# Moving ScalarE's decays, a group's norm and a weight split in a fused four-layer kernel

### What is the reference?

```python
x = x + _layernorm(_L0_attn_ref(_layernorm(x), W_q, W_k, W_v, W_o))   # 16 heads of 64, causal, with carried states S, C
x = x + _layernorm(_L0_ffn_ref(_layernorm(x), router_w, ...))         # 8 experts, 2 chosen by token, and 2 shared ones
x = x + _layernorm(_L1_attn_ref(_layernorm(x), A_log, W_delta, ...))  # selective scan, 16 states for each feature
x = x + _layernorm(_L1_ffn_ref(_layernorm(x), Wr, W1, b1, W2, b2))    # 2 of 8 experts, chosen once for all tokens
```

```python
# first layer, by token
S_K = S_K + k_t[..., :, None] * k_t[..., None, :]
C_QV = C_QV + q_t[..., :, None] * v_t[..., None, :]
# third layer, by token
decay = jnp.exp(d_t[:, :, None] * A)
h = h * decay + (d_t * x_t)[:, :, None] * b_t[:, None, :]
y = jnp.einsum('bdn,bn->bd', h, c_t)
```

### What was edited?

ScalarE's `behind(0)` stands behind the copies of keys and of turned weights (and behind the group's normed rows and `scan_input` in a preparing slot) in place of standing ahead of them; the last slot's branch keeps its order. VectorE does a group's norm without a pause in its program ahead of the slot's state sum and the row's norm, and GpSimd's powers follow that order. The expert weights are split in slots 1 and 2, five experts in each.

```diff
-SPLIT_IN = {1: range(0, 4), 2: range(4, 7), 3: range(7, NE)}
+SPLIT_IN = {1: range(0, 5), 2: range(5, NE)}
...
                 if g is not None:
                     result_rstd(g)
+                if g is not None:
+                    next_rstd(g)
                 if t >= 0:
                     row_rstd(t)
-                if g is not None:
-                    next_rstd(g)
...
                 copy("q0", q_T[odd][:, 0:W])
                 copy("q1", q_T[odd][:, W:2 * W])
-                behind(0)
                 copy("k0", k_tok[:, 0:W])
                 copy("k1", k_tok[:, W:2 * W])
                 if prepared is not None:
...
                     copy("wt1", w_tok[:, W:2 * W])
                 if prepared is not None:
                     scan_input(prepared)
+                behind(0)
                 copy("v0", v_tok[odd][:, 0:W])
                 copy("v1", v_tok[odd][:, W:2 * W])
                 behind(1)
...
                 if prepared is not None:
                     group_start(prepared)
+                    group_sum(prepared)
+                    group_end(prepared)
                 if not first and not last:
                     added("s", S_sb)
                 if t >= 0:
                     row_start(t)
-                if prepared is not None:
-                    group_sum(prepared)
-                if prepared is not None:
-                    group_end(prepared)
```

### What does the profiler show before the change?

The page is one execution under the profiler, slowest core; times in us unless marked ns, Lnnn a source line. Parts: engine busy times, 40 slices in busy tenths (PEclk is TensorE's granted clock), DMA queues, the critical chain, the costliest instruction groups (busy, mean ns, idle before and its releaser), DMA issues. The chain is left out here.

```text
span 782.6 us, 18007 instructions
## 1 busy us (share of the span) xinstructions
PE 656.2 (84%) x6992; PEld 575.5 (74%) x6992; DVE 510.6 (65%) x1343; ACT 350.3 (45%) x803; POOL 316.7 (40%) x312
## 2 busy tenths in 40 slices
PE   5999799899799979997999799979986946553994
PEld 4898798799589958995899589958985834442773
DVE  6468464575566556765676567565775799466896
ACT  2533335354545454445444554455335264362451
POOL 3032201350664066406640664166316256331764
PEclk9999899999999999998999999999997977755998
DMA  9300001240224032402240233033205206001000
GB/s 318 98 15 15 2 1 31 72 119 2 55 81 111 2 71 78 99 3 77 72 99 1 77 85 86 2 98 77 73 3 166 78 18 199 0 1 54 1 28 27
DMA packets 35130, 48.86 MB, mean 62 GB/s; under 512 B 3811, under 2 KB 16741, under 8 KB 34661
## 3 DMA queue, kind: packets, MB, share of 16 engines
q1 hardware_dynamic: 35044, 47.71, 22.1%
HBM read 42.20 MB, written 1.31 MB: 56 GB/s over the span
## 5 line engine op out<-in xcount | busy, mean ns | idle before, releaser
L1260 ACT ACTIVATE arena<-bank 128x512 f32<-128x512 f32 x222 | 122.3, 598 | 82.4 <-PE bank L812 33.9
L1340 ACT ACTIVATE arena<-bank 128x256 f32<-128x256 f32 x160 | 61.3, 383 | 134.0 <-PE bank L1032 134.0
L1030 PE MATMUL bank<-arena_r,weights_r 128*128 128x256 f32 x320 | 99.1, 310 | 12.1 <-DVE arena L1681 5.8
L1681 DVE TENSOR_TENSOR arena<-bank,arena 128x256 f32<-128x256 f32 x160 | 67.1, 423 | 53.2 <-ACT arena L1340 52.4
L1701 DVE TENSOR_TENSOR arena<-bank,mask 128x512 f32<-128x512 f32 x128 | 79.3, 680 | 19.9 <-PE bank L869 14.6
L1032 PE MATMUL bank<-arena_r,weights_r 128*128 128x256 f32 x320 | 92.2, 288 | 0.0
L1031 PE MATMUL bank<-arena_r,weights_r 128*128 128x256 f32 x320 | 92.1, 288 | 0.0
L1204 ACT ACTIVATE bank<-delta,negA 128x256 f32<-128x256 f32 x128 | 55.7, 476 | 77.6 <-DVE hs L1564 62.7
L1010 PE MATMUL bank<-w2T,arena 128*128 128x128 f32 x640 | 85.3, 276 | 0.3
L611 POOL TENSOR_TENSOR r_rstd<-r_var,neg_half 128x2 f32<-128x2 f32 (+1 forms) x16 | 14.4, 899 | 171.8 <-DVE r_var L1506 171.4
L1711 DVE TENSOR_TENSOR arena<-bank,arena 128x512 f32<-128x512 f32 x28 | 19.4, 691 | 93.1 <-PE bank L826 93.1
(11 more groups left out here) (206 smaller groups left out, 1408.5 us busy)
## 6 DMA issues: line engine op xcount, KB each, us to landing
bc_ring<-bc_rows SPq DMA_DIRECT2D x48, 512.0 KB, 5.0
arena<-bc_rows SPq DMA_DIRECT2D x16, 512.0 KB, 10.6
arena<-arena SPq DMA_DIRECT2D x32, 128.0 KB, 5.0
x<-x_dram SPq DMA_DIRECT2D x4, 256.0 KB, 7.9
weights<-w1T_dram SPq DMA_DIRECT2D x1, 1024.0 KB, 5.7
weights<-w3T_dram SPq DMA_DIRECT2D x1, 1024.0 KB, 8.0
w2T<-w2T_dram SPq DMA_DIRECT2D x1, 1024.0 KB, 10.2
arena<-W_dram SPq DMA_DIRECT2D x4, 256.0 KB, 2.8
```

The costliest lines, as they stand in the source:

```text
L1030: pe.matmul(ab, w_hi[:, e, part_m], xg_hi, start=True, stop=False)
L1260: act.activation(dst, bank[bank_of(job)][:], ACT.Copy).then_inc(drained[bank_of(job)], 1)
L1340: act.activation(sil[:, m, :], bank[2 * m][:, 0:G], ACT.Silu).then_inc(sil_ready, 1)
L1681: dve.tensor_tensor(hid[:, i % 2, m, :], bank[2 * m + 1][:, 0:G], sil[:, m, :], ALU.mult)\
```

### What were the times without the change?

| | us |
|---|---|
| median of three runs (782.02 to 783.31) | 783.15 |
| the profiled execution | 784.41 |
| its span | 782.6 |
| TensorE busy | 656.2 |
| VectorE busy | 510.6 |
| ScalarE busy | 350.3 |
| GpSimd busy | 316.7 |

### What happened to the run time?

Run time went down by 4.1%.

| | before | after |
|---|---|---|
| median, us | 782.59 (4 runs, 780.76 to 783.31) | 749.81 (4 runs, 747.83 to 751.87) |
| the profiled execution, us | 784.41 | 751.87 |
| its span, us | 782.6 | 750.1 |
| TensorE busy, us | 656.2 | 645.3 |

The ratio is 0.9585, with a 95% interval of 0.9549 to 0.9620: 32.8 us less. The instructions are the same 18007.

A forecast was written before the change was run, and what follows sets the result against it. TensorE was taken to set the pace in the attention slots, its few waits being what could return. 7 (odd slots) + 23 (even slots) + 2 (slot 3) = 32 us off 783.15 gave 751 us, range 741 to 765.

The forecast's parts named there:

- Odd slots, 7 us forecast: Six odd slots with scan steps: TensorE's second value projection waits 1.40 us for a bank; 1.1 us a slot returns, 7 us.
- The discount for a row norm that would become tight: Odd slots: 1.1 us a slot taken from a 1.40 us wait, since ScalarE's row norm then becomes tight.
- Even slots, 23 us forecast: Five even slots with steps: TensorE's 4.08 us wait for normed rows and most of its slow stretch go; 4.7 us each.
- the slow stretch behind it: Even slots, after TensorE's wait for normed rows: eight transposes take 1.97 us that took 1.05 before the wait; most goes.
- a new wait of the delta product: Even slots: the delta product then waits for ScalarE's copy of the B and C rows, behind the moved decays.
- The split in two slots, 2 us forecast: Slot 3: the first expert group's 4.59 us wait goes; more parts in slot 2 push VectorE about 2 us later; net 2.
- slot 4 under 1 us: Slot 4, which has no scan steps, was to give under 1 us.
- The way it could have been slower: Third scan about 5 us later behind moved decays holds score masks, over 2 us in each of eleven slots: 795 us.

### Why was the prediction right, and where its terms were off?

The forecast was 751 us (741 to 765); 749.81 us was measured. The main cause is that ScalarE works in order: waiting for VectorE's first scan of a slot, it held back copies that TensorE needed. With the decays put behind those copies alone, the kernel took 761.24 us against 782.41, 21 of the 33 us. Most of the rest came with the group's norm in one go, as the split of the weights alone changed nothing that can be measured.

*Odd slots, 7 us forecast.* TensorE stood 1.40 us in such a slot for a bank that ScalarE empties, and 1.1 us of it were expected back. The trace shows 9.06 us over six slots, about 1.5 us in each: the wait went whole. The discount for a row norm that would become tight was too large; that norm costs TensorE 0.19 us.

*Even slots, 23 us forecast.* TensorE's wait for a group's normed rows and most of the slow stretch behind it were to go, less a new wait of the delta product: 4.7 us in each of five slots. The trace shows 19.88 us, 4.0 in each. The mechanism held. In the slot that was read, the 4.08 us wait fell to 0.58 us; the granted clock in the stretch behind it rose from 0.54 to 1.00, so eight transposes took 1.09 us and not 1.97; and the delta product waits 0.81 us for a copy, as forecast. The clock agrees with what the Trainium skill says ("TensorE: Matmul & The Clock Gate", Part 1: The HAM clock gate), that the engine's default is the throttled clock and activity releases it.

Two things in the size were off. First, the 4.7 us came from one slot, and that was the slowest of the five: it gave 4.74 us, the others 3.45 to 4.07. From the group's transposes to the end of the delta product it had taken 6.61 us, the others 5.35 to 5.74, as their clock was low for a smaller part of it. So the others had less to give back.

Second, the sum lacked a new wait of 0.72 us in each even slot. GpSimd computes the power that a row's norm needs late in its chain (346.58 us in the slot that was read). VectorE's bias from it then ran beside GpSimd's next multiply and took 1.23 us; ScalarE stood 2.53 us at that norm, and the copies of attention outputs behind it came too late for TensorE's last scores. With the decays moved alone, this wait stood in just the two even slots in which the bias was that slow, and was at most 0.15 us in the three in which it took 0.16 us. The tight row norm had been foreseen in the odd slots, where it cost next to nothing, and not in the even ones. With that norm put behind the copies the wait was gone, whether the bias was slow or not; the kernel took 745.91 us, and the even slots gave 4.9 us each.

*The group's norm in one go.* Alone it took the kernel to 772.04 us: masks and first scan come earlier, and with them all that ScalarE did behind that scan; but the large wait stayed, at 3.36 us. The two parts overlap: alone they give 14.30 and 10.52 us in the even slots, together 19.88. With the row norm out of the way the whole gives 24.32, nearly their sum of 24.82, which suggests that most of what was lost between them is that one wait. It isn't shown, as the decays alone had that wait too in two slots, and were not run without it.

*The split in two slots, 2 us forecast with slot 4 under 1 us.* The 4.59 us wait of the first expert group went, and with the slow TensorE behind it (a granted clock of 0.50) slot 4 gained 6.67 us; but slot 3 lost 4.92 us. Two more parts were sized at 2 us on VectorE; its ten casts took 5.86 us where six had taken 2.91, so 2.95 us, and the wait that grew to 4.86 us left TensorE slow behind it, which the sum had not counted there. From slot 3 through slot 4 the trace gains 1.75 us (6.67 - 4.92). The split alone measured 781.56 us, a ratio of 0.9992 (0.9976 to 1.0008): no measurable difference, and at most 1.9 us, so the 2 us are not borne out.

*The way it could have been slower.* The forecast named as the danger a third scan some 5 us later, held by its moved decays. The scan never waited for them. In all eleven slots it starts 0.09 us behind GpSimd's drive, before and after, and the decays, now behind four more copies, were still ready at least 1.6 us ahead of it. In the even slot that was read it starts 5.34 us after the first scan, where it was 5.29 us before.

*A match by luck in part.* The forecast's 32 us and the measured 32.8 agree better than the terms do: 2 us too little in the odd slots and 3 too much in the even ones. In the two profiled executions 2.07 of the 32.5 us lie at the start, ahead of anything that was changed; how much of that is in the medians the traces can't say. And of the even slots just the one that was read gave what was forecast for all.

### What carries over to other kernels?

On an engine that works in order, look for a wait that stands ahead of work whose input is long ready and for which the bottleneck waits: moving the wait behind that work is free as long as what it guards has slack. That slack can be read from how long before its use it ends: in the even slot that was read, the decays ended 2.9 us ahead of the third scan before the change, and 1.9 us after it. A wait that has gone makes the next one visible, so after sizing it, follow each queue one item further for what now comes too early, in every kind of slot. Read a wait and what follows it in several slots before one stands for all: the stretch behind the same 4.08 us wait took from 5.35 to 6.61 us. Where a step waits for several inputs, look up when each of them ended: the name in the row was that of other decays, and the drive was what counted. Moving a load to another stage only helps if that stage's engine has room: a wait of 4.59 us went, and one elsewhere grew from 1.91 to 4.86 us.

### What did the runs show of the hardware?

A wait can cost more than its length, as TensorE's clock can fall with it. Behind the wait of 4.86 us in slot 3 the granted clock was 0.50, and 16 products took 2.08 us, not 1.16; over the 6.60 us behind each of the five waits of 4.08 us it was 0.54 to 0.78; behind waits of 0.58 to 0.82 us it stayed at 1.00. The same wait need not cost the same: behind 1.91 us in slot 3 of the kernel before, the 16 products took 1.16 us; behind 1.92 us in the same place, with nothing changed but the group's norm, which starts only in slot 4, they took 2.06 us.

VectorE's two-element bias of a group took 0.16 us when GpSimd stood idle and 1.23 us beside GpSimd's multiply of 1.28 us, and the row's bias behaves the same: it began at 347.16 us, 0.06 us after such a multiply, and ended with it. With the decays moved alone, such a bias that began 0.01 us ahead of the multiply took 0.16 us. The Trainium skill ("SBUF — State Buffer", Who interferes with whom) states that a VectorE instruction with two SBUF inputs contends with a GpSimd instruction that reads SBUF, that the port pair which the two share is an exclusive lock, and that issue order decides who is blocked; the trace agrees. Putting the group's norm in one go moved its bias out of that shadow.

In the first slot, the same projection matmuls took 0.63 us each before, until about 18.6 us, and 0.39 us after: 2.1 us that no edit explains. They took 0.63 us behind the wait in slot 3, too, where 0.50 of the clock was granted. No clock is on record for these matmuls: the records begin at 18.66 us before and at 13.79 us after. So a clock that rose later in the one execution is likely, but not shown.
